# Query-state product of a linear-attention kernel as two row tiles

## The chip, the cores and the metric

The kernel runs on all 8 cores of one Trainium2 chip. Each core works on one of the 8 batch rows (4096 tokens of 1024 features) and nothing is exchanged between cores. The metric is the device time in microseconds of the slowest core. Three runs of the kernel before gave 1003.59, 1003.94 and 1004.97 us, median 1003.94.

## The reference, cut to what matters

```python
x = x + 0.5 * ffn(layernorm(x))      # ffn: fft, complex product, ifft, real part, bias
n = layernorm(x)
q = (n @ wq) split into 16 heads of 64;  k = v = n split likewise
attn = tril(q @ k^T) @ v             # per head, causal, no softmax
x = x + attn
x = x + 0.5 * ffn(layernorm(x))
```

The FFN is linear, so the kernel folds its transforms into one 1024x1024 matrix in a prologue. As the attention has no softmax, it is computed in chunks of 128 tokens: the output of chunk g is the masked score product within the chunk times v, plus q times the state S. S is the 64x64 sum of v^T v over all earlier chunks, one per head.

## The kernel before, in words

There are 32 chunks of 128 tokens, named g, worked in 16 pairs P. Within pair P the program calls a1 = 2P and b1 = 2P+1 the chunks in attention, a, b the two before (their second FFN, kind 3) and a2, b2 the two after (their first FFN, kind 1). Each engine has its own instruction stream, written out by hand in the order of the pairs; engines meet only through semaphores (a wait_ge holds everything behind it on that engine). Every product is done in two float16 planes, a rounded part (names with U or X) and a rest (V or Y).

For TensorE the order inside a pair is: FFN blocks and transposes of the neighbouring chunks, 8 query blocks (pe_query, results in ps_A), then alternately pe_score (masked scores of 8 heads, w = 0 or 1, to ps_T), FFN blocks as filling, pe_state (adds the chunk's v^T v to ps_S) and pe_value. pe_value(g, w) writes the attention output of heads 8w to 8w+7 into the single PSUM bank ps_B. If g > 0 it first adds q times the state (line 504), then the scores times v (line 515). The state of an even head and the odd one beside it lie in one 128x128 block of sU and sV, the even head in rows 0 to 63 and columns 0 to 63, the odd one in the other corner, with zeros elsewhere; so one matmul with K=128 and N=128 does two heads. Eight of them (four head pairs, two planes) stand in one call. GpSimd writes the zeros once (lines 361 to 364).

pe_score and pe_state use tile_position: two matmuls with 64 rows (score) or 64 columns (state) of the array each stand side by side.

VectorE and ScalarE follow TensorE. sc_state and ve_state (lines 750 and 988) copy ps_S to the planes sU, sV, in two operations of 64 partitions each. ve_att(g, w) (line 998) adds ps_B to half w of the residual row R and sums it for the mean; pe_value waits until the add before has freed ps_B (semaphore m_e[2]). After both adds, sc_var(3, g) on ScalarE makes mean and sum of squares, gp_rstd on GpSimd the power -1/2, ve_norm(3, g) on VectorE the normalized row nA, and pe_transpose(3, g) on TensorE reads that. gp_bias adds the FFN bias to R on GpSimd. ve_query and sc_query evict ps_A to qX and qY; ps_A[1] holds query blocks 4 to 7 in all pairs but the last (there it is ps_A[0]), and after that the FFN of b2.

Of the kernel before, what the change touches and what calls it, by code (L numbers as in the profile page):

```python
# [12 lines left out]
ALU = mybir.AluOpType  # L13
# [29 lines left out]
def build_program():  # L43
# [15 lines left out]
    with contextlib.ExitStack() as S0:  # L59
# [46 lines left out]
        m_bh = sem("m_bh")  # L106
        m_sz = sem("m_sz")

# [90 lines left out]
        vV = [E0(nc.sbuf_tensor("vV%d" % j, [128, 1024], F16)) for j in range(2)]  # L199
        sU = [E0(nc.sbuf_tensor("sU0", [128, 1024], F16))]  # L200
        sV = [E0(nc.sbuf_tensor("sV0", [128, 1024], F16))]
        wMY = E0(nc.sbuf_tensor("wMY", [128, 8192], F16))
# [6 lines left out]
        wQX = E0(nc.sbuf_tensor("wQX", [128, 8192], F16))  # L209
        sU.append(E0(nc.sbuf_tensor("sU1", [128, 1024], F16)))  # L210
        sV.append(E0(nc.sbuf_tensor("sV1", [128, 1024], F16)))
        E0(nc.sbuf_tensor("pad2", [128, 3072], F32))
        wQY = E0(nc.sbuf_tensor("wQY", [128, 8192], F16))
# [13 lines left out]
        def qbank(P, half):  # L227
            return 1 - half if P == NP - 1 else half

        def bank(i):  # L230
# [114 lines left out]
        @block.gpsimd  # L345
        def _(gp):
            gp.memset(s_ones[:, :], 1.0).then_inc(m_ones, 1)
            gp.memset(sexp[:, 0:1], -0.5).then_inc(m_exp, 1)
            gp.memset(sexp[:, 1:2], 0.5).then_inc(m_exp, 1)
            gp.wait_ge(m_exp, 2)  # L350
            gp_rstd(gp, 1, 0)
            gp_rstd(gp, 1, 1)
            gp_scales(gp, 0, 0.5)
            gp.wait_ge(m_bh, 1)
            gp.wait_ge(m_my, 2)
            gp_bias(gp, 1, 0)
            gp.wait_ge(m_my, 4)
            gp_bias(gp, 1, 1)
            gp_scales(gp, 1, 1.0 / QK)
            gp.wait_ge(m_v, 4)  # L360
            for j in range(2):
                gp.memset(sU[j][:, :], 0.0).then_inc(m_sz, 1)
                gp.memset(sV[j][:, :], 0.0).then_inc(m_sz, 1)
            gp_rstd(gp, 2, 0)
            for P in range(NP):
                a, b, a1, b1, a2, b2 = [2 * P - 2 + i for i in range(6)]
                gp_rstd(gp, 2, b1)
                if P < NP - 1:
# [31 lines left out]
        def pe_ffn(pe, k, g, a, parts):  # L400
            i = RPOS[k, g] % 3
            for part in parts:
# [12 lines left out]
                if part == 7:  # L415
                    last.then_inc(m_f[k], 1)

        def pe_ffn_halves(pe, g, a):
# [58 lines left out]
        def pe_state(pe, g):  # L477
            pe.wait_ge(m_vu, g + 1)
            pe.wait_ge(m_vv, g + 1)
            if g:  # L480
                pe.wait_ge(m_su, 2 * g)
                pe.wait_ge(m_sv, 2 * g)
            for p in range(NH // 2):
# [10 lines left out]
        def pe_value(pe, g, w):  # L494
            j = g % 2
            if g or w:
                pe.wait_ge(m_e[2], 2 * g + w)
            if g:
                pe.wait_ge(m_su, 2 * g)
                pe.wait_ge(m_sv, 2 * g)  # L500
                for p in range(4 * w, 4 * w + 4):
                    t0 = 256 * p + 128 * j
                    for n, (qq, ss) in enumerate(((qX, sU[j]), (qY, sV[j]))):
                        pe.matmul(ps_B[:, 128 * (p % 4):128 * (p % 4 + 1)], qq[:, t0:t0 + 128],  # L504
                                  ss[:, 128 * p:128 * (p + 1)],
                                  start=(p % 4 == 0 and n == 0), stop=False,
                                  skip_group_check=True)
            pe.wait_ge(m_vv, g + 1)
            pe.wait_ge(m_ay, 4 * (g // 2) + 2 * w + j + 1)
            for p in range(4 * w, 4 * w + 4):  # L510
                for half in range(2):
                    h = 2 * p + half
                    c0 = 1024 * w + 512 * half + 128 * (p % 4)
                    for n, (aa, vv) in enumerate(((sX, vU), (sY, vV))):
                        last = pe.matmul(ps_B[:, 64 * (h % 8):64 * (h % 8) + 64],  # L515
                                         aa[j][:, c0:c0 + 128],
                                         vv[j][:, 64 * h:64 * h + 64],
                                         start=(g == 0 and h % 8 == 0 and n == 0),
                                         stop=(h % 8 == 7 and n == 1), skip_group_check=True)
            last.then_inc(m_o, 1)  # L520

        @block.tensor
        def _(pe):
# [68 lines left out]
            for P in range(NP - 1):  # L592
# [157 lines left out]
        def sc_state(se, g):  # L750
            se.wait_ge(m_st, g + 1)
            if g:
                se.wait_ge(m_o, 2 * g)
            else:
                se.wait_ge(m_sz, 4)
            s4 = sU[(g + 1) % 2][:, :].rearrange("p (f h c) -> p f h c", h=2, c=64)
            for half in range(2):
                rows = slice(64 * half, 64 * half + 64)
                se.activation(s4[rows, :, half, :],
                              ps_S[rows, :].rearrange("p (f c) -> p f c", c=64),  # L760
                              AF.Copy, scale=1.0 / SPH).then_inc(m_su, 1)

        def sc_var(se, k, g):
# [6 lines left out]
            else:  # L770
                se.wait_ge(m_e[2], 2 * g + 2)
                se.activation(sqj[:, 0:2], m[:, 0:2], AF.Copy, scale=-1.0 / D,  # L772
                              accum_out=m[:, 2:3]).then_inc(m_mu[3], 1)
# [214 lines left out]
        def ve_state(ve, g):  # L988
            u4 = sU[(g + 1) % 2][:, :].rearrange("p (f h c) -> p f h c", h=2, c=64)
            v4 = sV[(g + 1) % 2][:, :].rearrange("p (f h c) -> p f h c", h=2, c=64)  # L990
            for half in range(2):
                rows = slice(64 * half, 64 * half + 64)
                ve.wait_ge(m_su, 2 * g + half + 1)
                ve.scalar_tensor_tensor(v4[rows, :, half, :], u4[rows, :, half, :], 1.0 - SPH,
                                        ps_S[rows, :].rearrange("p (f c) -> p f c", c=64),
                                        op0=ALU.mult, op1=ALU.add).then_inc(m_sv, 1)

        def ve_att(ve, g, w):
            r = R[g % NSLOT][:, 512 * w:512 * (w + 1)]
            ve.wait_ge(m_o, 2 * g + w + 1)  # L1000
            if g >= 2:
                ve.wait_ge(m_mu[3], g - 1)
            ve.scalar_tensor_tensor(r, ps_B[:, :], sc_(1, 4), r, op0=ALU.mult,
                                    op1=ALU.add, accum_out=mv[3][g % 2][:, w:w + 1]
                                    ).then_inc(m_e[2], 1)
# [67 lines left out]
        def _(ve):  # L1073
# [65 lines left out]
            for P in range(NP):  # L1139
# [57 lines left out]
                ve_state(ve, a1)  # L1197
                ve_att(ve, a1, 0)
                ve_score(ve, a1, 1)
                ve_mask(ve, b1, 1)  # L1200
                ve_att(ve, a1, 1)
                ve_score(ve, b1, 1)
                if more:
                    ve_ffn(ve, 1, a2, 0)
                    ve_att(ve, b1, 0)
                    ve.wait_ge(m_t[1], a2 + 1)
                    ve_norm(ve, 3, a1, nA[0])
                    ve_state(ve, b1)
                    ve.wait_ge(m_t[2], a1 + 1)
                    ve_norm(ve, 2, a2, n2[0])  # L1210
                    ve_att(ve, b1, 1)
                    ve_rest(ve, 3, a1)
                    ve.wait_ge(m_t[1], b2 + 1)
                    ve_norm(ve, 3, b1, nA[1])
                else:
                    ve_att(ve, b1, 0)
                    ve_norm(ve, 3, a1, nA[0])
                    ve_att(ve, b1, 1)
                    ve_ffn(ve, 3, b, 1)
                    ve_rest(ve, 3, a1)  # L1220
# [68 lines left out]
```

## Time and profile before

| | before |
|---|---|
| median of 3 runs | 1003.94 us |
| profiled execution, own time | 1001.72 us |
| its span (core 6, the slowest of 994.9 to 999.8) | 999.8 us |
| TensorE matmul busy | 944.1 us, 94%, 8660 instructions |
| VectorE busy | 711.8 us, 71% |
| ScalarE busy | 419.8 us, 42% |
| GpSimd busy | 234.9 us, 23% |
| granted TensorE clock, mean of core 6 | 0.989 |

Busy is the time in which at least one instruction of the engine is in progress. A timeline row begins with the start in us from the start of the span and the time from there to the end of the last instruction merged in it; x8 means eight instructions in a row. Matmuls overlap, so the duration of one is not what it costs. What TensorE spends on one is the distance between starts.

### The profile page before, as it was taken

Reading aid. Unit: us, or ns where it says so; the run is one execution under the profiler, and the core shown is the slowest. Engines: PE = TensorE matmul, PEld = TensorE weight load, DVE = VectorE, ACT = ScalarE, POOL = GpSimd, SP = SyncE. Lnnn points to the kernel's source line nnn. Section 1 sums busy time; section 2 is a strip of 40 time slices with the busy share of each in tenths; the row PEclk is TensorE's granted clock in tenths of the full one; section 3 lists DMA queues with packets and bytes.
Section 4 is the critical chain, followed back from the end, with each engine's and each line's share of the span. In section 5 each row is a group of like instructions: output and inputs, shape, how many; then the busy total and the mean of one; then the engine's idle time right before and its main releaser. Section 6 shows DMA issues by size and latency. Waiting matters only on the chain.

```text
span 999.8 us, 23088 instructions; the slowest of 8 cores (994.9 to 999.8 us)
## 1 busy us (share of the span) xinstructions
PE 944.1 (94%) x8660; PEld 639.1 (64%) x8660; DVE 711.8 (71%) x884; ACT 419.8 (42%) x614; POOL 234.9 (23%) x279
## 2 busy tenths in 40 slices
PE   1897699999999999999999999999999999999997
PEld 1685375757667576767576665757675666757574
DVE  5978868686777758586767777585857686775654
ACT  2665635252534335352525344352525343442522
POOL 0014023213130413232131403132221314031302
PEclk9998799999999999999999999999999999999999
DMA  9652200202020110102020101101020201000001
GB/s 274 216 163 90 85 2 2 85 2 85 2 79 9 43 43 23 64 2 86 2 85 2 71 16 43 43 23 64 2 86 2 85 3 65 22 23 23 1 23 64
DMA packets 14988, 52.46 MB, mean 52 GB/s; under 512 B 1569, under 2 KB 1825, under 8 KB 14881
## 3 DMA queue, kind: packets, MB, share of 16 engines
q1 hardware_dynamic: 14882, 51.00, 15.0%
q8 instruction: 72, 1.18, 0.5%
q14 instruction: 34, 0.28, 0.1%
HBM read 34.22 MB, written 16.78 MB: 51 GB/s over the span
## 4 chain that ended last, share of the span: by engine, by line
PE 84%; DVE 5%; issue 4%; ACT 4%; DMA 2%; SPq 0%; DVEq 0%; ACTq 0%; POOL 0%; POOLq 0%
PE ps_A L410 38%; PE ps_A L452 11%; PE ps_A L455 11%; PE ps_T L390 9%; PE ps_T L471 3%; PE ps_B L504 3%; PE ps_B L515 3%; PE ps_S L487 2%; PE ps_A L440 1%; DVE qY L961 1%; DMA tst<-tab 1%; ACT qX L738 1%; PE ps_all L538 1%; DMA wqA<-wq 1%; PE ps_all L540 1%
## 5 line engine op out<-in xcount | busy, mean ns | idle before, releaser
L410 PE MATMUL ps_A<-wMX,pU 128*128 128x512 f16 x976 | 226.0, 379 | 1.3 <-ACT pU L729 1.3
L410 PE MATMUL ps_A<-wMY,pV 128*128 128x512 f16 x976 | 226.2, 379 | 0.0
L343 POOL TENSOR_TENSOR R<-R,sbias 128x1024 f32<-128x1024 f32 x64 | 150.2, 2357 | 53.6 <-DVE nA L913 21.2
L410 PEld LDWEIGHTS ps_A<-wMX,pU 128*128 128x128 f16 x976 | 91.8, 98 | 101.2 <-issue 1.5
L410 PEld LDWEIGHTS ps_A<-wMY,pV 128*128 128x128 f16 x976 | 93.0, 98 | 98.7
L747 ACT ACTIVATE sX<-sM 128x1024 f16<-128x1024 f32 x64 | 67.6, 1057 | 191.2 <-DVE sM L974 140.3
L452 PE MATMUL ps_A<-qU,wQX 128*128 128x256 f16 x1024 | 134.6, 275 | 4.1 <-DVE qV L928 4.1
L961 DVE SCALAR_TENSOR_TENSOR qY<-ps_A,qX 128x512 f16<-128x512 f32 x64 | 44.3, 692 | 129.8 <-ACT qX L738 129.8
L335 POOL TENSOR_SCALAR rstd<-mv 128x1 f32<-128x1 f32 x64 | 12.3, 192 | 519.4 <-ACT sqj L775 519.3
L455 PE MATMUL ps_A<-qV,wQY 128*128 128x256 f16 x1024 | 133.6, 274 | 0.0
L452 PEld LDWEIGHTS ps_A<-qU,wQX 128*128 128x128 f16 x1024 | 98.1, 98 | 22.7 <-issue 4.9
L455 PEld LDWEIGHTS ps_A<-qV,wQY 128*128 128x128 f16 x1024 | 100.6, 98 | 12.1
L729 ACT ACTIVATE pU<-ps_T 128x1024 f16<-128x1024 f32 x64 | 65.5, 1023 | 93.2 <-PE ps_T L390 93.2
L933 DVE SCALAR_TENSOR_TENSOR pV<-pU,ps_T 128x1024 f16<-128x1024 f16 x64 | 78.1, 1221 | 21.5 <-ACT pU L729 21.5
L738 ACT ACTIVATE qX<-ps_A 128x512 f16<-128x512 f32 x64 | 37.6, 587 | 124.8 <-PE ps_A L455 124.8
L974 DVE TENSOR_TENSOR sM<-ps_T,smask 128x1024 f32<-128x1024 f32 x64 | 78.1, 1220 | 16.1 <-PE ps_T L471 16.1
L983 DVE SCALAR_TENSOR_TENSOR sY<-sX,sM 128x1024 f16<-128x1024 f16 x64 | 78.0, 1219 | 4.8 <-ACT sX L747 4.8
L775 ACT ACTIVATE sqj<-R,mv 128x1024 f32<-128x1024 f32 x64 | 73.5, 1149 | 6.7 <-ACT sqj L772 0.7
L390 PE MATMUL ps_T<-sid,nA 128*128 128x128 f32 x512 | 67.9, 276 | 5.2 <-DVE pV L933 5.1
L390 PEld LDWEIGHTS ps_T<-sid,nA 128*128 128x128 f32 x512 | 58.7, 143 | 11.7 <-issue 5.8
L718 ACT ACTIVATE qU<-ps_T 128x1024 f16<-128x1024 f32 x32 | 32.7, 1023 | 73.8 <-PE ps_T L390 73.8
L338 POOL TENSOR_TENSOR rstd<-rstd,sexp 128x1 f32<-128x1 f32 x96 | 57.0, 594 | 15.1 <-POOL rstd L335 0.9
(106 smaller groups left out, 1363.9 us busy)
## 6 DMA issues: line engine op xcount, KB each, us to landing
R<-x SPq DMA_DIRECT2D x32, 512.0 KB, 3.5
out<-R SPq DMA_DIRECT2D x31, 512.0 KB, 2.6
wqA<-wq SPq DMA_DIRECT2D x8, 512.0 KB, 7.0
wst<-wra SPq DMA_DIRECT2D x4, 512.0 KB, 10.5
wst<-wrb SPq DMA_DIRECT2D x4, 512.0 KB, 11.8
wst<-wia SPq DMA_DIRECT2D x4, 512.0 KB, 12.5
wst<-wib SPq DMA_DIRECT2D x4, 512.0 KB, 14.3
tst<-tab SPq DMA_DIRECT2D x2, 1024.0 KB, 14.3
```

Source lines behind the costliest of these rows:

```text
L338: gp.tensor_tensor(r2[:, 1:2], r2[:, 0:1], sexp[:, 0:1], op=ALU.pow).then_inc(m_rs[k], 1)
L343: gp.tensor_tensor(r[:, :], r[:, :], sbias[:, :], op=ALU.add).then_inc(m_b[k], 1)
L390: last = pe.matmul(ps_T[:, 128 * i:128 * (i + 1)], src[:, 128 * i:128 * (i + 1)], sid[:, :], is_transpose=True, start=(i % 4 == 0), stop=( ...
L410: last = pe.matmul(ps_A[a][:, 512 * h:512 * (h + 1)], plane[:, 128 * kb:128 * (kb + 1)], w[:, 1024 * kb + 512 * h:1024 * kb + 512 * (h + 1 ...
L452: pe.matmul(slot, tile128(wQX, kb, ob), qU[:, 256 * kb:256 * (kb + 1)], start=(kb == 0), stop=False)
L455: last = pe.matmul(slot, tile128(wQY, kb, ob), qV[:, 256 * kb:256 * (kb + 1)], start=False, stop=(kb == 7))
L729: se.activation(pU[i % 3][:, :], ps_T[:, :], AF.Copy, scale=1.0 / SPH).then_inc(m_pu[k], 1)
L747: se.activation(sX[g % 2][:, 1024 * w:1024 * (w + 1)], sM[n % 2][:, :], AF.Copy, scale=VA / VS).then_inc(m_ax, 1)
L775: se.activation(sqj[:, :], R[g % NSLOT][:, :], AF.Square, bias=m[:, 2:3], accum_out=m[:, 3:4]).then_inc(m_mv[k], 1)
L933: ve.scalar_tensor_tensor(pV[i][:, :], pU[i][:, :], 1.0 - SPH, ps_T[:, :], op0=ALU.mult, op1=ALU.add).then_inc(m_pv[k], 1)
L974: ve.tensor_tensor(sM[n % 2][:, :].rearrange("p (h q) -> p h q", q=128), src[:, :].rearrange("p (h q) -> p h q", q=128), smask[:, :].unsqu ...
L983: ve.scalar_tensor_tensor(sY[g % 2][:, 1024 * w:1024 * (w + 1)], sX[g % 2][:, 1024 * w:1024 * (w + 1)], -VS * VA, sM[n % 2][:, :], op0=ALU ...
```

## The change

1. The state planes sU and sV become dense: 128x512, even heads in rows 0 to 63 and odd heads in rows 64 to 127, as ps_S has them. sc_state and ve_state become one operation of 128 partitions each. The zero fill on GpSimd goes. Padding keeps the other buffers at their addresses.
2. The state product runs as two row tiles, each with K=64, N=64. Even heads go to ps_B, odd heads to the second half of the ps_A buffer that holds query blocks 4 to 7. The scores times v go to the same two banks by parity, so a bank is complete only after both calls w = 0 and w = 1.
3. ve_att takes a parity in place of a half: it waits for both value calls of the chunk and reads and writes R in pieces of 64 columns with a stride of 128. Its calls stand later in VectorE's order; for b1 the odd heads come first. pe_value waits for the adds only at w = 0.
4. As the FFN of b2 is gathered in ps_A[1], whose second half is now in use until the odd add of b1, pe_ffn_half does it by halves: first half with both planes, then the second half behind a wait for that add. In the last pair FFN part 7 moves ahead of value(b1,0), and the FFN of a1 waits for the odd add.
5. sc_var for kind 3 gets a wait for an earlier instruction of ScalarE, which writes the same scratch tile sqj.

```diff
+        def oddbank(g):
+            return qbank(g // 2, 1)
...
-            gp.wait_ge(m_v, 4)
-            for j in range(2):
-                gp.memset(sU[j][:, :], 0.0).then_inc(m_sz, 1)
-                gp.memset(sV[j][:, :], 0.0).then_inc(m_sz, 1)
...
+        def pe_ffn_half(pe, g, a, h, plane):
+            i = RPOS[1, g] % 3
+            pe.wait_ge((m_pu, m_pv)[plane][1], g + 1)
+            x, w = ((pU[i], wMX), (pV[i], wMY))[plane]
+            for kb in range(8):
+                last = pe.matmul(ps_A[a][:, 512 * h:512 * (h + 1)],
+                                 x[:, 128 * kb:128 * (kb + 1)],
+                                 w[:, 1024 * kb + 512 * h:1024 * kb + 512 * (h + 1)],
+                                 start=(plane == 0 and kb == 0), stop=(plane == 1 and kb == 7))
+            if h == 1 and plane == 1:
+                last.then_inc(m_f[1], 1)
...
         def pe_value(pe, g, w):
             j = g % 2
-            if g or w:
-                pe.wait_ge(m_e[2], 2 * g + w)
+            dst = (ps_B, ps_A[oddbank(g)][:, 512:1024])
+            if w == 0:
+                pe.wait_ge(m_px, 4 * (g // 2) + 4)
+                pe.wait_ge(m_py, 4 * (g // 2) + 4)
+                if g:
+                    pe.wait_ge(m_e[2], 2 * g)
             if g:
-                pe.wait_ge(m_su, 2 * g)
-                pe.wait_ge(m_sv, 2 * g)
+                pe.wait_ge(m_su, g)
+                pe.wait_ge(m_sv, g)
                 for p in range(4 * w, 4 * w + 4):
                     t0 = 256 * p + 128 * j
                     for n, (qq, ss) in enumerate(((qX, sU[j]), (qY, sV[j]))):
-                        pe.matmul(ps_B[:, 128 * (p % 4):128 * (p % 4 + 1)], qq[:, t0:t0 + 128],
-                                  ss[:, 128 * p:128 * (p + 1)],
-                                  start=(p % 4 == 0 and n == 0), stop=False,
-                                  skip_group_check=True)
+                        for half in range(2):
+                            rows = slice(64 * half, 64 * half + 64)
+                            pe.matmul(dst[half][:, 64 * p:64 * p + 64], qq[rows, t0:t0 + 128],
+                                      ss[rows, 64 * p:64 * p + 64],
+                                      start=(p == 0 and n == 0), stop=False,
+                                      tile_position=(64 * half, 0), skip_group_check=True)
...
-                        last = pe.matmul(ps_B[:, 64 * (h % 8):64 * (h % 8) + 64],
+                        last = pe.matmul(dst[half][:, 64 * p:64 * p + 64],
...
-                pe_ffn(pe, 1, b2, 1, range(2))
+                pe_ffn_half(pe, b2, 1, 0, 0)
                 pe_value(pe, b1, 1)
                 pe.wait_ge(m_ma, 4 * P + 4)
                 pe_transpose(pe, 3, a1, nA[0])
-                pe_ffn(pe, 1, b2, 1, range(2, 6))
+                pe_ffn_half(pe, b2, 1, 0, 1)
+                pe.wait_ge(m_e[2], 2 * b1 + 1)
+                pe_ffn_half(pe, b2, 1, 1, 0)
                 pe_t_read(pe, 3, a1)
                 pe_transpose(pe, 2, a2, n2[0])
-                pe_ffn(pe, 1, b2, 1, range(6, 8))
+                pe_ffn_half(pe, b2, 1, 1, 1)
...
-            pe_ffn(pe, 3, b, 1, (6,))
+            pe_ffn(pe, 3, b, 1, (6, 7))
             pe_value(pe, b1, 0)
-            pe_ffn(pe, 3, b, 1, (7,))
             pe_value(pe, b1, 1)
             pe.wait_ge(m_ma, 4 * P + 4)
             pe_transpose(pe, 3, a1, nA[0])
-            pe.wait_ge(m_px, 4 * NP)
-            pe.wait_ge(m_py, 4 * NP)
+            pe.wait_ge(m_e[2], 2 * b1 + 1)
...
         def ve_state(ve, g):
+            ve.wait_ge(m_su, g + 1)
+            ve.scalar_tensor_tensor(sV[(g + 1) % 2][:, :], sU[(g + 1) % 2][:, :], 1.0 - SPH,
+                                    ps_S[:, :], op0=ALU.mult, op1=ALU.add).then_inc(m_sv, 1)
...
+        def ve_att(ve, g, half):
+            r = R[g % NSLOT][:, :].rearrange("q (p h c) -> q p h c", h=2, c=64)[:, :, half, :]
+            src = (ps_B, ps_A[oddbank(g)][:, 512:1024])[half]
+            ve.wait_ge(m_o, 2 * g + 2)
...
                 ve_state(ve, a1)
-                ve_att(ve, a1, 0)
                 ve_score(ve, a1, 1)
                 ve_mask(ve, b1, 1)
+                ve_att(ve, a1, 0)
                 ve_att(ve, a1, 1)
                 ve_score(ve, b1, 1)
                 if more:
                     ve_ffn(ve, 1, a2, 0)
-                    ve_att(ve, b1, 0)
                     ve.wait_ge(m_t[1], a2 + 1)
                     ve_norm(ve, 3, a1, nA[0])
                     ve_state(ve, b1)
+                    ve_att(ve, b1, 1)
+                    ve_att(ve, b1, 0)
                     ve.wait_ge(m_t[2], a1 + 1)
                     ve_norm(ve, 2, a2, n2[0])
-                    ve_att(ve, b1, 1)
```

## Rows read from the trace of the kernel before

**Rows 1.** The page: span, and busy us, share and instructions of each engine.
```profile
span 999.8 us, 23088 instructions; the slowest of 8 cores (994.9 to 999.8 us)
PE 944.1 (94%) x8660; PEld 639.1 (64%) x8660; DVE 711.8 (71%) x884; ACT 419.8 (42%) x614; POOL 234.9 (23%) x279
```

**Rows 2.** Waits of TensorE, whole run: waiter, releaser, us in total, times, longest.
```profile
PE ps_T L471 <- DVE qY L961: 7.6, 16, 1.5
...
PE ps_B L504 <- DVE R L1003: 0.9, 2, 0.4
```

**Rows 3.** Groups by form: busy us and mean ns; then idle before.
```profile
L961 DVE SCALAR_TENSOR_TENSOR qY<-ps_A,qX 128x512 f16<-128x512 f32 x64 | 44.3, 692 | 129.8 <-ACT qX L738 129.8
L994 DVE SCALAR_TENSOR_TENSOR sV<-sU,ps_S 64x512 f16<-64x512 f16 x62 | 42.2, 681 | 1.0
...
L759 ACT ACTIVATE sU<-ps_S 64x512 f16<-64x512 f32 x62 | 36.4, 588 | 1.1
...
L504 PE MATMUL ps_B<-sU,qX 128*128 128x128 f16 x248 | 34.5, 220 | 1.0 <-DVE R L1003 0.9
```

**Rows 4.** Timeline of TensorE around a score product: start, us, what.
```profile
521.39 1.04 PE L452 MATMUL ps_A<-qU,wQX 128*128 128x256 f16 x8
522.26 1.04 PE L455 MATMUL ps_A<-qV,wQY 128*128 128x256 f16 x8
...
523.30 0.23 PE L471 MATMUL ps_T<-qY,qV 64*128 64x128 f16 x2
...
523.63 0.23 PE L471 MATMUL ps_T<-qY,qV 64*128 64x128 f16 x2
523.80 1.05 PE L452 MATMUL ps_A<-qU,wQX 128*128 128x256 f16 x8
```

**Rows 5.** Timeline of TensorE around a state update.
```profile
528.84 1.04 PE L455 MATMUL ps_A<-qV,wQY 128*128 128x256 f16 x8
...
529.86 0.20 PE L487 MATMUL ps_S<-vV 128*64 128x64 f16 x2
...
530.30 0.20 PE L487 MATMUL ps_S<-vV 128*64 128x64 f16 x2
530.43 1.90 PE L410 MATMUL ps_A<-wMX,pU 128*128 128x512 f16 x8
```

**Rows 6.** Timeline of TensorE, state product and the product behind it.
```profile
535.01 0.22 PE L504 MATMUL ps_B<-sU,qX 128*128 128x128 f16 x1
...
535.46 0.19 PE L515 MATMUL ps_B<-vU,sX 128*128 128x64 f16 x1
535.49 0.19 PE L515 MATMUL ps_B<-vV,sY 128*128 128x64 f16 x1
```

**Rows 7.** Timelines of four engines, from the adds of a1 to the transposes.
```profile
539.58 0.75 DVE L1003 SCALAR_TENSOR_TENSOR R<-ps_B,scal,R 128x512 f32<-128x512 f32 x1 [0.27 <-PE ps_B L515]
540.25 0.08 DVE L1003 DVE_READ_ACCUMULATOR R<-ps_B,scal,R 128x1 f32 x1
...
541.67 0.23 PE L504 MATMUL ps_B<-sU,qX 128*128 128x128 f16 x1
...
542.62 0.55 POOL L338 TENSOR_TENSOR rstd<-rstd,sexp 128x1 f32<-128x1 f32 x1
...
543.63 0.81 DVE L917 TENSOR_SCALAR nA<-R,mv,rstd 128x1024 f32<-128x1024 f32 x1
...
545.24 1.07 PE L390 MATMUL ps_T<-sid,nA 128*128 128x128 f32 x8
...
546.07 0.81 DVE L917 TENSOR_SCALAR n<-R,mv,rstd 128x1024 f32<-128x1024 f32 x1 [0.31 <-POOL rstd L338]
...
549.60 1.04 PE L390 MATMUL ps_T<-sid,n 128*128 128x128 f32 x8
```

**Rows 8.** Timelines of VectorE and TensorE in the last pair.
```profile
978.14 0.81 DVE L917 TENSOR_SCALAR nA<-R,mv,rstd 128x1024 f32<-128x1024 f32 x1 [0.55 <-POOL rstd L338]
...
979.10 1.06 PE L390 MATMUL ps_T<-sid,nA 128*128 128x128 f32 x8
```

More of the change, by code:

```diff
@@ L106, in build_program @@
         m_bh = sem("m_bh")
-        m_sz = sem("m_sz")
         m_dx = [sem("m_dx%d" % i) for i in range(NSLOT)]
@@ L199, in build_program @@
         vV = [E0(nc.sbuf_tensor("vV%d" % j, [128, 1024], F16)) for j in range(2)]
-        sU = [E0(nc.sbuf_tensor("sU0", [128, 1024], F16))]
-        sV = [E0(nc.sbuf_tensor("sV0", [128, 1024], F16))]
+        sU = [E0(nc.sbuf_tensor("sU0", [128, 512], F16))]
+        sV = [E0(nc.sbuf_tensor("sV0", [128, 512], F16))]
+        E0(nc.sbuf_tensor("pad6", [128, 512], F32))
         wMY = E0(nc.sbuf_tensor("wMY", [128, 8192], F16))
@@ L209, in build_program @@
         wQX = E0(nc.sbuf_tensor("wQX", [128, 8192], F16))
-        sU.append(E0(nc.sbuf_tensor("sU1", [128, 1024], F16)))
-        sV.append(E0(nc.sbuf_tensor("sV1", [128, 1024], F16)))
-        E0(nc.sbuf_tensor("pad2", [128, 3072], F32))
+        sU.append(E0(nc.sbuf_tensor("sU1", [128, 512], F16)))
+        sV.append(E0(nc.sbuf_tensor("sV1", [128, 512], F16)))
+        E0(nc.sbuf_tensor("pad2", [128, 3584], F32))
         wQY = E0(nc.sbuf_tensor("wQY", [128, 8192], F16))
@@ L495, in pe_value @@
             j = g % 2
-            if g or w:
-                pe.wait_ge(m_e[2], 2 * g + w)
+            dst = (ps_B, ps_A[oddbank(g)][:, 512:1024])
[4 more added lines that the diff above has]
+                    pe.wait_ge(m_e[2], 2 * g)
             if g:
-                pe.wait_ge(m_su, 2 * g)
-                pe.wait_ge(m_sv, 2 * g)
+                pe.wait_ge(m_su, g)
+                pe.wait_ge(m_sv, g)
                 for p in range(4 * w, 4 * w + 4):
@@ L514, in pe_value @@
                     for n, (aa, vv) in enumerate(((sX, vU), (sY, vV))):
-                        last = pe.matmul(ps_B[:, 64 * (h % 8):64 * (h % 8) + 64],
+                        last = pe.matmul(dst[half][:, 64 * p:64 * p + 64],
                                          aa[j][:, c0:c0 + 128],
                                          vv[j][:, 64 * h:64 * h + 64],
-                                         start=(g == 0 and h % 8 == 0 and n == 0),
-                                         stop=(h % 8 == 7 and n == 1), skip_group_check=True)
+                                         start=(g == 0 and p == 0 and n == 0),
+                                         stop=(n == 1), skip_group_check=True)
             last.then_inc(m_o, 1)
@@ L753, in sc_state @@
                 se.wait_ge(m_o, 2 * g)
[L754 to L761, printed above, removed]
+            se.activation(sU[(g + 1) % 2][:, :], ps_S[:, :], AF.Copy,
+                          scale=1.0 / SPH).then_inc(m_su, 1)
         def sc_var(se, k, g):
@@ L771, in sc_var @@
                 se.wait_ge(m_e[2], 2 * g + 2)
+                if g < NG - 1:
+                    se.wait_ge(m_mv[2], g + 2)
+                else:
+                    se.wait_ge(m_mv[3], g)
                 se.activation(sqj[:, 0:2], m[:, 0:2], AF.Copy, scale=-1.0 / D,
@@ L988, in ve_state @@
         def ve_state(ve, g):
[L989 to L1000, printed above, removed]
+            ve.wait_ge(m_su, g + 1)
[5 more added lines that the diff above has]
+            ve.wait_ge(m_o, 2 * g + 2)
             if g >= 2:
                 ve.wait_ge(m_mu[3], g - 1)
-            ve.scalar_tensor_tensor(r, ps_B[:, :], sc_(1, 4), r, op0=ALU.mult,
-                                    op1=ALU.add, accum_out=mv[3][g % 2][:, w:w + 1]
+            ve.scalar_tensor_tensor(r, src[:, :].rearrange("q (p c) -> q p c", c=64), sc_(1, 4),
+                                    r, op0=ALU.mult, op1=ALU.add,
+                                    accum_out=mv[3][g % 2][:, half:half + 1]
                                     ).then_inc(m_e[2], 1)
@@ L1215, in _ @@
                 else:
-                    ve_att(ve, b1, 0)
                     ve_norm(ve, 3, a1, nA[0])
                     ve_att(ve, b1, 1)
+                    ve_att(ve, b1, 0)
                     ve_ffn(ve, 3, b, 1)
```

## The prediction

> **What bounds the kernel now.** I read the page's engine table first. TensorE's matmuls are busy 94% of a 999.8 us span, VectorE 71%, ScalarE 42% [rows 1]; the DMA queues hardly matter. Then the waits of TensorE: over the whole run it waited 7.6 us, in 16 pieces, for the query rest qY ahead of a score product, and 0.9 us, in 2 pieces, for a residual add to free ps_B ahead of a state product [rows 2]. So TensorE's own instruction stream sets the time, and other engines set it only where one of their results comes later than TensorE's turn. A matmul's duration in the groups view is a latency (219 ns for one state product, [rows 3]); what a matmul costs TensorE is the distance from its start to the next start. Therefore I priced everything from starts in the timeline.
>
> The program's own time in the profiled execution is 1001.72 us, 1.9 above its span; the median of the runs is 1003.94, 2.2 above that. I work out a difference on the profiled execution and add it to the median.
>
> **The state product, removed form.** One pe_value call with a state holds 8 matmuls of K=128, N=128, from 535.01 to the first intra-chunk matmul at 535.46: 0.45 us, 0.056 each [rows 6]. Half of every such product is multiplication with the zero blocks of sU and sV. There are 248+248 such matmuls [rows 3], thus 62 calls.
>
> **The new form.** 8 pairs of K=64, N=64 matmuls on row tiles 0 and 64. Two costs:
>
> (a) *The pair.* No row shows a row-tiled pair of N=64. Nearest rows: the score product is row-tiled with N=128, its pairs start 0.33/6 = 0.055 apart [rows 4] (two matmuls in the time of 128 columns, so the tiles do run side by side). The state update is column-tiled with N=64, and its pairs start 0.44/14 = 0.031 apart [rows 5]. One untiled matmul of N=64 takes 0.03 (535.46 to 535.49, [rows 6]). Lower end 0.029, upper end 0.056 (no gain from the shorter N). I take 0.032, from the state update, which has the same N and the same two loads per pair. The new operation differs from it in loading 128 columns of weights instead of 64, but 128 columns are loaded for every matmul of the 0.03 stream in [rows 6] too.
>
> (b) *The change of tiling.* Before the score block the 8 query matmuls start at 522.26 and the next 8 at 523.80: 1.54 us, of which the first 8 take 0.87 (as from 521.39 to 522.26, 0.109 each), so the block takes 0.67. Its 8 pairs are 0.45. So 0.22 goes into entering and leaving the row-tiled form [rows 4]. The state update gives the same: 528.84 to 530.43 is 1.59, less 0.87 and less 16 x 0.032 = 0.51, is 0.21 [rows 5]. I take 0.215 for in and out, half of it for one switch.
>
> Of the 62 calls, 47 follow full-width matmuls (FFN, or the previous value product). New: 8 x 0.032 + 0.215 = 0.471; old 0.448; +0.023 each, +1.1 us. The other 15 (head of value(b1,0), right behind pe_state in all pairs but the last) already pay one switch out of the column-tiled form. There the new form adds one switch, 0.108, if going from column to row tiles costs like the others (no row shows it; between 0 and 0.215): 0.256 + 0.108 - 0.448 = -0.084, -1.3 us. Sum -0.2 us; with pairs of 0.029 it is -1.8, with 0.056 it is 47 x 0.215 + 15 x 0.108 = +11.7.
>
> The page "TensorE: Matmul & The Clock Gate" of the Trainium skill (Back-to-back issue gap) puts N of 1 to 64 at a floor of some 25 ns from start to start, and "TensorEngine Tiling (Array Packing)" of the Trainium skill (Instruction Overhead) warns: "Don't take tiling factor from a dimension that's already small". That speaks against this change, which halves N from 128 to 64 and doubles the matmuls. By that floor a pair would cost 0.050 instead of 0.032 and the sum would be 47 x 0.167 + 15 x 0.060 = +8.7 instead of -0.2. The state update contradicts it as a floor for tiled matmuls: two starts in every 0.031 us [rows 5].
>
> **VectorE and ScalarE.** ve_state goes from 62 operations of 681 ns on 64 partitions to 31 on 128 partitions, sc_state from 62 of 588 ns likewise [rows 3]. A 128x512 rest costs 692 ns (qY, [rows 3]), so VectorE sheds 42.2 - 21.5 = 21 us and ScalarE 18 us. I cost both at nothing: neither engine's load bounds. The 7.6 us of waits for qY [rows 2] stay, because that rest hangs on the query matmuls just before it, and ve_state comes behind it in VectorE's order. The memsets leave GpSimd while it waits anyway: nothing (0 to 0.1). The residual adds keep 512 elements per partition and only change stride: nothing, bounded by 0 and, say, a third more (0.25 each; the rival below prices it). pe_ffn_half issues the same 32 matmuls and the same 32 loads in another order: nothing.
>
> **The waits moved.** Both residual adds of a chunk now wait for both value products. In the steady pair shown, the add of a1 behind value(a1,1) starts at 539.58 [rows 7]. Now att(a1,0) starts there and att(a1,1) at 540.25, where that one's sum is read out, 0.67 later; it ends 541.0.
> - TensorE's value(b1,0) waits for both. Its turn is 541.67 [rows 7]: 0.6 to spare, nothing. Its intra-chunk score rest and the m_px, m_py waits were met long before (pe_score of the same P asked for the same counts).
> - The variance chain (ScalarE's mean and squares, GpSimd's power) starts 0.67 later: the power ends 543.84 instead of 543.17 [rows 7], and norm(3,a1) on VectorE can start about 0.1 behind it, 543.95. Before, it started at 543.63, held by the add of b1 ahead of it; that add is now behind. In the tail a norm started at 978.14 and the transpose that reads it at 979.10, 0.96 later [rows 8]; so the transpose could start at 544.91, and its turn is 545.24 [rows 7], some 0.06 earlier with the cheaper call behind pe_state. About 0.27 us is left. Nothing, but this is the tightest place.
> - att(b1,1) and att(b1,0) now stand ahead of norm(2,a2): it starts at about 546.9 instead of 546.07, and the transpose is due at 549.60 [rows 7]. Nothing. On GpSimd gp_bias(3,a1) and, queued behind it, gp_rstd(3,b1) move by the same 0.8; VectorE's norm(3,b1) and what is queued behind it follow by 0.8 at most. I take nothing for it; should it not be absorbed, it is rival 2 at a later transpose.
> - The second half of ps_A[1] is free for TensorE once att(b1,1) ends, about 546.3. pe_ffn_half(h=1) has its turn past the middle between the transposes of 545.24 and 549.60 [rows 7], about 547.8. Nothing.
> - sc_var's new wait is for an instruction earlier on ScalarE itself: nothing.
>
> **The last pair.** Here FFN part 7 moves ahead of value(b1,0), and the two waits of 0.45 us for ps_B [rows 2] go, as each parity has its own bank. But the end does not follow from them. The transpose of a1 at 979.10 starts just when norm(3,a1), which waited for GpSimd, allows it [rows 8], and this chain again starts a residual add later. TensorE is done with its value products by about 978.1 and then waits; the transpose, pU and the last FFN blocks move by +0.7 us. What was late from ps_B is now late from the variance.
>
> Sum: +1.1 - 1.3 + 0.7 = +0.5 us, 1004.4 us. About 0.2% (2.0 us) is what a measurement of this kernel can tell from no change, so I forecast no change. Its own range, from pairs of 0.029 to 0.036, is 1002.8 to 1006.
>
> **Rivals.**
> 1. *Pairs no faster than the score's, or bound by two issues* (0.050 to 0.056). For it: no row has a row-tiled pair faster than 0.055. Against it: that spacing is just the 128 columns, and tiled pairs of N=64 run at 0.031. +8.7+0.7 to +11.7+0.7: 1013.3 to 1016.3. Chance 0.10 (the rule quoted above is in it).
> 2. *The variance chain becomes the bound in every pair*: slower. Place: transpose(3,a1). It decides from 0.27 us on. If the two strided adds took 0.25 more each, the chain is 0.5 later, 0.23 x 15 = +3.5, in all 1007.9; with a full microsecond 15 x 0.73 = +11. For it: the margin is the thinnest of the period, and the tail shows the same chain binding. Against it: the strides are over whole 256-byte pieces, and the chain is made of four measured durations. Chance 0.17.
> 3. *Changing from column to row tiles is free* and pairs take 0.029: 47 x -0.001 + 15 x (0.232 - 0.448) = -3.3, +0.7 for the tail: 1001.3. For it: both are tiled forms. Against it: leaving the state update for full width costs like leaving the score. Chance 0.13.
> The likeliest case has the remaining 0.60.
>
> **Numbers.** Faster by over 0.2%: rival 3 and a little of the main case, 0.17. Within: 0.55. Slower: rivals 1 and 2, 0.28. The range goes from rival 3 to a middling rival 2, 1001.2 to 1009.0, leaving out rival 1 and the far part of rival 2.
>
> **What would show it.** 992 state-product matmuls in place of 496; pair starts 0.032 apart (rival 1: 0.05 or more); first pair to first intra-chunk matmul some 0.35 us, and 0.1 lost ahead of the first pair. VectorE busy about 691 us, ScalarE about 402. Between value(b1,1) and transpose(3,a1) no gap in the pairs before the last (rival 2: a wait for VectorE's nA, 15 times), and one gap over 1 us in the last pair. The waits for ps_B gone, the 7.6 us for qY unchanged. Wrong is the forecast if the time moves by over 2 us.

## The result, and the profile after

The changed kernel took 1005.86 us in the median of 13 runs, the kernel before 1003.31 in 13 runs beside it. Leaving disturbed runs out, the ratio is 1.0022 (95% interval 1.0014 to 1.0030), so 1.4 to 3.0 us slower, 2.2 at the middle. The forecast was 1004.4 us, 0.5 us over the kernel before, and "no change", with 2 us as the limit: the time is 1.5 us above the forecast, and the move of 2.2 us lies at that limit, with an interval that reaches to both sides of it. That the kernel became slower at all is clear of the noise.

The page of the changed kernel, first its span and engine line, then two groups by form:

```profile
span 1004.1 us, 24089 instructions; the slowest of 8 cores (999.8 to 1004.1 us)
PE 946.0 (94%) x9156; PEld 627.6 (63%) x9156; DVE 687.3 (68%) x853; ACT 399.8 (40%) x583; POOL 232.0 (23%) x275
...
L1006 DVE SCALAR_TENSOR_TENSOR sV<-sU,ps_S 128x512 f16<-128x512 f16 x31 | 21.0, 678 | 0.0
L772 ACT ACTIVATE sU<-ps_S 128x512 f16<-128x512 f32 x31 | 18.1, 583 | 0.0
```

Against [rows 1] and [rows 3]: 496 matmuls more on TensorE, 24 us less on VectorE and 20 us less on ScalarE. One operation on 128 partitions takes 678 ns where one on 64 took 681. An add with the stride of 128 takes what it took before (748 to 749 ns against 750). Of all this relief at most a part of the 0.5 us of the first pair, below, reached the time of the run.

TensorE's waits of the changed kernel (waiter, releaser, us, times, longest), to be read beside [rows 2]:

```profile
PE ps_T L483 <- DVE qY L977: 7.6, 16, 1.5
...
PE ps_T L390 <- DVE nA L933: 1.7, 1, 1.7
```

The waits for the query rest are unchanged and those of ps_B for VectorE are gone. One wait is new, for nA, in the last pair.

To find the place of a difference I took the starts of the pe_state blocks as marks on all 8 cores (medians or ranges over the cores):

| stretch | before | after |
|---|---|---|
| state a1 of the first pair to that of the second | 54.4 to 54.5 us | 53.96 us |
| one later pair (median of 14) | 55.10 us | 55.10 to 55.12 us |
| state a1 of the last pair but one to that of the last | 48.9 us | 49.02 to 49.08 us |
| last state to the last matmul | 31.40 to 31.41 us | 33.3 to 33.7 us |

So the first pair gained 0.5 to 0.6 us and the last stretch lost 1.9 to 2.3 us. A typical pair between them costs what it cost before; all 14 together lost 0.3 to 0.4 us, of which 0.12 to 0.18 stand in the last of them, from the last pair but one to the last. The sum, +1.7 to +2.2 us on the eight cores, lies within the measured interval. Ahead of the first state (140 to 147 us) the cores differ by several us in every execution, so I read nothing from that stretch.

Timeline of the changed kernel's TensorE from a state update to the products behind it (start, us, what):

```profile
543.22 0.20 PE L499 MATMUL ps_S<-vV 128*64 128x64 f16 x2
543.47 0.19 PE L522 MATMUL ps_B<-sU,qX 64*128 64x64 f16 x1
543.47 0.20 PE L522 MATMUL ps_A<-sU,qX 64*128 64x64 f16 x1
543.49 0.19 PE L522 MATMUL ps_B<-sV,qY 64*128 64x64 f16 x1
543.51 0.19 PE L522 MATMUL ps_A<-sV,qY 64*128 64x64 f16 x1
543.52 0.19 PE L522 MATMUL ps_B<-sU,qX 64*128 64x64 f16 x1
...
543.67 0.19 PE L522 MATMUL ps_B<-sV,qY 64*128 64x64 f16 x1
543.68 0.19 PE L522 MATMUL ps_A<-sV,qY 64*128 64x64 f16 x1
543.81 0.20 PE L533 MATMUL ps_B<-vU,sX 128*128 128x64 f16 x1
```

The pairs start 0.029 apart (543.49 to 543.67 is six pairs), so the row tiles do run side by side at N=64. Where a row merges two matmuls (x2), its time is the start of the first, 0.01 ahead of the second; the distances behind a block are counted from the second. The first pair starts 0.239 behind the last state matmul, where the old product started 0.129 behind it (both are medians of 15 such places; 541.67 in [rows 7] is one of them before the change). Behind the last pair 0.123 pass before the next matmul.

In the last pair, VectorE and GpSimd, then TensorE:

```profile
980.21 0.55 POOL L342 TENSOR_TENSOR rstd<-rstd,sexp 128x1 f32<-128x1 f32 x1
...
980.87 0.81 DVE L933 TENSOR_SCALAR nA<-R,mv,rstd 128x1024 f32<-128x1024 f32 x1 [1.86 <-POOL rstd L342]
...
981.82 1.06 PE L390 MATMUL ps_T<-sid,nA 128*128 128x128 f32 x8 [1.70 <-DVE nA L933]
984.21 5.30 PE L410 MATMUL ps_A<-wMX,pU 128*128 128x512 f16 x16 [1.32 <-ACT pU L747]
989.34 1.04 PE L390 MATMUL ps_T<-sid,nA 128*128 128x128 f32 x8
```

The transpose starts 0.95 behind the start of the norm, where [rows 8] has 0.96; it waited for it 1.70 us. Then comes what was not forecast: the 16 FFN matmuls take 5.30 us, where before the change they took 3.61:

```profile
981.48 3.61 PE L410 MATMUL ps_A<-wMX,pU 128*128 128x512 f16 x16 [1.32 <-ACT pU L729]
```

Windows of the changed kernel's core 6 (length; busy time of TensorE's matmuls, of its weight loads, of VectorE, ScalarE and GpSimd; granted clock; DMA share and GB/s), and below them one of the kernel before over the same block:

```profile
981.80:984.20 2.40, 1.06 (x8) 0.87 (x9) 2.40 (x6) 1.16 (x3) 2.36 (x1) 1.00 0.00 0
984.20:987.50 3.30, 3.29 (x8) 1.17 (x9) 1.90 (x3) 1.29 (x3) 0.74 (x2) 0.52 0.41 159
987.50:989.50 2.00, 2.00 (x11) 1.03 (x10) 0.11 (x1) 0.00 (x0) 1.75 (x1) 0.94 0.02 8
```

```profile
981.40:985.00 3.60, 3.52 (x16) 1.50 (x17) 2.03 (x2) 1.36 (x4) 0.79 (x3) 1.00 0.36 146
```

TensorE was granted half clock (1.2 instead of 2.4 GHz) for 3.3 us, just after some 4 us in which it had been busy for little more than the transpose. The page "TensorE: Matmul & The Clock Gate" of the Trainium skill (HAM oscillation) describes a matmul kernel in which TensorE's waits for data bring the half clock back, so that the matmuls behind each wait start slow. The trace agrees in kind: behind waits of 1.70 and 1.32 us, with 8 transposes between them, this block took 1.7 us more.

### The profile page after: what moved, and what is told of

Read it like the earlier page. It is cut to its first block, busy times and chain, and to the rows that moved or that the text cites. A ratio compares the mean times of both kernels' runs of the same rounds, so it can differ in the third digit from the quotient of the medians.

```text
span 1004.1 us, 24089 instructions; the slowest of 8 cores (999.8 to 1004.1 us)
## 1 busy us (share of the span) xinstructions
PE 946.0 (94%) x9156; PEld 627.6 (63%) x9156; DVE 687.3 (68%) x853; ACT 399.8 (40%) x583; POOL 232.0 (23%) x275
## 4 chain that ended last, share of the span: by engine, by line
PE 82%; DVE 5%; issue 4%; ACT 4%; DMA 3%; SPq 0%; POOL 0%; DVEq 0%; ACTq 0%; POOLq 0%
PE ps_A L410 29%; PE ps_A L464 11%; PE ps_A L467 11%; PE ps_A L423 10%; PE ps_T L390 8%; PE ps_T L483 4%; DMA wst<-wib 3%; PE ps_B L533 2%; PE ps_S L499 2%; PE ps_B L522 2%; PE ps_A L533 1%; PE ps_A L452 1%; DVE qY L977 1%; ACT qX L756 1%; DMA wqA<-wq 1%
## 5 line engine op out<-in xcount | busy, mean ns | idle before, releaser
L410 PE MATMUL ps_A<-wMX,pU 128*128 128x512 f16 x736 | 171.0, 382 | 1.3 <-ACT pU L747 1.3
L410 PE MATMUL ps_A<-wMY,pV 128*128 128x512 f16 x736 | 169.3, 379 | 0.0
L410 PEld LDWEIGHTS ps_A<-wMX,pU 128*128 128x128 f16 x736 | 69.7, 98 | 81.0 <-issue 3.8
L410 PEld LDWEIGHTS ps_A<-wMY,pV 128*128 128x128 f16 x736 | 69.6, 98 | 74.0
L933 DVE TENSOR_SCALAR nA<-R,mv,rstd 128x1024 f32<-128x1024 f32 x32 | 26.0, 813 | 51.4 <-POOL rstd L342 51.4
```

What stands on the lines that cost most here:

```text
L410: last = pe.matmul(ps_A[a][:, 512 * h:512 * (h + 1)], plane[:, 128 * kb:128 * (kb + 1)], w[:, 1024 * kb + 512 * h:1024 * kb + 512 * (h + 1 ...
```

## The experiments

Theory at the start: the state product as a whole call costs the same (streaming halved, a way in and out of the tiled form added); the loss is the tail, 0.7 us from the later variance chain and 1.6 from the clock. Rivals: the row-tiled matmuls themselves, a wait behind pe_state, the DMA in the tail.

**e1, the last pair's filling moved.**

```diff
-            pe_ffn(pe, 3, b, 1, (6, 7))
+            pe_ffn(pe, 3, b, 1, (6,))
             pe_value(pe, b1, 0)
             pe_value(pe, b1, 1)
+            pe_ffn(pe, 3, b, 1, (7,))
```

> Last pair only: FFN part 7 goes behind value(b1,1) instead of ahead of value(b1,0), nothing else. Theory (the tail lost 0.7 us to the later variance chain and 1.7 us to 16 FFN matmuls at the granted clock 0.5 that followed TensorE's gaps): the transpose of a1 still starts where norm(3,a1) allows it, but the gap ahead of it is 1.0 us instead of 1.9 and the clock stays at 1.0; the last 16-matmul FFN block behind it takes 3.6 us instead of 5.3, the tail from the last pe_state to the end is 1.7 us shorter. Time against the kernel before within 0.1%. Rival (the slow block is a matter of the block itself or of the DMA beside it, not of what TensorE did before): it stays at 5.3 us and the time at +0.2%.

Measured 1.0015 (1.0005 to 1.0025), where a time within 0.1% was expected. The last stretch was 32.13 us on four cores and 33.67 to 33.70 on the other four. One kernel shows both. Core 0 and core 2, the FFN block:

```profile
978.65 3.61 PE L410 MATMUL ps_A<-wMX,pU 128*128 128x512 f16 x16 [1.32 <-ACT pU L748]
```

```profile
982.80:986.00 3.20, 3.20 (x8) 1.16 (x9) 1.80 (x3) 1.28 (x3) 0.74 (x2) 0.52 0.40 160
```

The block took 3.61 us at clock 1.00 on core 0 and ran at clock 0.52 on core 2 (5.30 us). Both cores had the chunk's DMA beside it (154 and 160 GB/s), and so had the kernel before (146 GB/s at clock 1.00), so the DMA is not what slows it. The expectation missed in one point: the gap was not shortened. Without part 7 ahead of it, value(b1,0) waited 1.2 us for the residual add (core 2), and 0.7 us were left ahead of the transpose; together the same 1.9. The time is set by the slowest of 8 cores, so half of the cores at full clock help little.

**e2, twice the changes of tiling.** In pe_value the loops over four head pairs become two rounds over two:

```diff
+            for h0 in (0, 2):
...
-                for p in range(4 * w, 4 * w + 4):
+                    for p in range(4 * w + h0, 4 * w + h0 + 2):
```

> Each value call is cut in two: state product of two head pairs, their scores times v, state product of the other two, their scores times v. The same matmuls, twice the changes between row tiles and full width. Theory (a way in and out of the row-tiled form costs 0.21 us whatever stands in it): +0.21 us in each of 62 calls, 13 us more than the changed kernel, 1.5% over the kernel before; pairs stay 0.029 apart. Rival (the price of the new form lies in its matmuls, and a switch is cheap when the next weights are loaded early): under 3 us more.

Measured 1.0141 (1.0126 to 1.0157), a pair 55.96 us instead of 55.10: +0.86, or 0.214 for each of the four calls. That is the price taken in the prediction (0.215). The matmuls are the same, so the rival falls. (The times of e2 contain a half clock in the tail too, on six of the eight cores; the price is read from the pairs in the middle.)

**e3, the state update moved away from the state product.**

```diff
                 pe_value(pe, a1, 1)
-                pe_ffn(pe, 1, a2, 0, range(6, 8))
                 pe_state(pe, b1)
+                pe_ffn(pe, 1, a2, 0, range(6, 8))
                 pe_value(pe, b1, 0)
```

> pe_state(b1) goes ahead of the two FFN parts instead of right ahead of value(b1,0), in all pairs but the last. Theory (going from column to row tiles costs two switches, as if by way of full width, so the two tiled blocks gain nothing by standing side by side): the two arrangements cost the same, the period of a pair stays at 55.1 us within 0.05, time as the changed kernel within 1 us. Rival (the 0.24 us ahead of the state product there is a wait for a semaphore, for instance the residual adds): it goes, the block behind the FFN parts costs what the others cost and the period falls by 0.1 us, 1.5 us in all.

Measured 1.0010 (1.0001 to 1.0019), period 55.10. As the theory said, but it does not prove it: a saving of 0.11 and a new switch of 0.10 would look the same. e5 shows that this is what happened. The two waits stand behind FFN matmuls here and cost nothing, and the state product pays its own way in. The ratio is 0.0012 under the changed kernel's, which the period doesn't explain; the intervals overlap.

**e4, one block of state product per chunk.** A new pe_carry(g) holds the 16 pairs of matmuls; pe_value keeps only the scores times v.

```diff
                 pe_score(pe, a1, 1)
+                pe_carry(pe, a1)
                 pe_ffn(pe, 1, a2, 0, range(2, 4))
...
                 pe_state(pe, b1)
+                pe_carry(pe, b1)
                 pe_value(pe, b1, 0)
```

> The state product of all 8 head pairs of a chunk stands in one block: for a1 right behind pe_score(a1,1), which is row-tiled too, for b1 ahead of value(b1,0). The same matmuls as in the changed kernel. Theory (0.21 us per way in and out, nothing between two blocks in the same tiling): a1 saves both its ways in and out, b1 one of two: 3 x 0.21 = 0.64 us in each of 15 pairs and as much in the last, some 10 us less than the changed kernel, 8 us (0.8%) under the kernel before, period 54.5 us. Rival (each matmul's own cost decides): no change.

Measured 0.9967 (0.9955 to 0.9979), 1000.16 us. Faster than both kernels, but only 3.3 us under the kernel before, where 8 were expected: the period fell by 0.37 us, not 0.64, and the last stretch grew to 34.4 to 34.7 us, with a half clock on all 8 cores that lasted about twice as long as in the changed kernel. Timeline of TensorE where the block of a1 follows the score:

```profile
528.41 0.23 PE L483 MATMUL ps_T<-qX,qU 64*128 64x128 f16 x2
528.46 0.24 PE L483 MATMUL ps_T<-qY,qV 64*128 64x128 f16 x2
528.68 0.19 PE L521 MATMUL ps_B<-sU,qX 64*128 64x64 f16 x1
```

Score pairs are 0.055 apart, yet 0.22 us pass before the next tiled pair, though the tiling doesn't change. The same 0.24 stands behind pe_state. At both places five waits stand in TensorE's queue, all of them met, behind short matmuls. That gave a new theory: it is the waits.

**e5, the changed kernel without two waits.** Three of the five are left.

```diff
             if w == 0:
-                pe.wait_ge(m_px, 4 * (g // 2) + 4)
-                pe.wait_ge(m_py, 4 * (g // 2) + 4)
                 if g:
                     pe.wait_ge(m_e[2], 2 * g)
```

> The changed kernel without the two waits for m_px and m_py that it adds at the head of pe_value(g, 0); pe_score of the same chunk has waited for the same counts, so nothing else alters. Theory W (the 0.239 us from the last matmul of pe_state(b1) to the first of the state product, 0.11 more than before the change, is TensorE working through its queue of waits, which short matmuls ahead don't hide): the distance falls to about 0.13, period 54.99 instead of 55.10 us, 1.7 us less in all; behind FFN matmuls the distance stays at 0.312. Theory S (column to row tiles costs two switches): it stays at 0.239, no change of time.

Measured 1.0006 (0.9995 to 1.0017); period 54.99 us, 0.11 less. The same place in its timeline:

```profile
541.19 0.20 PE L499 MATMUL ps_S<-vV 128*64 128x64 f16 x2
541.33 0.20 PE L520 MATMUL ps_B<-sU,qX 64*128 64x64 f16 x1
```

0.128 instead of 0.239, and behind FFN matmuls the distance stayed at 0.312. Theory W holds: going straight from column to row tiles costs one switch, not two. The last pair's arrangement is that of the changed kernel, and so are its waits (1.70 and 1.32 us), yet the last stretch was 32.13 us on three cores, 33.69 on one and 34.6 on four, on which the half clock again lasted about twice as long (on core 0 the mean granted clock is 0.54 over 977 to 984 us). There it cost 2.5 us.

**e6, the one-block kernel with one wait.**

```diff
         def pe_carry(pe, g):
-            pe.wait_ge(m_px, 4 * (g // 2) + 4)
-            pe.wait_ge(m_py, 4 * (g // 2) + 4)
             pe.wait_ge(m_e[2], 2 * g)
-            pe.wait_ge(m_su, g)
-            pe.wait_ge(m_sv, g)
```

(and the two waits of pe_value.)

> The one-block kernel (state product of a whole chunk in one block, a1's right behind the row-tiled score) with only one wait left ahead of the block, for the residual adds; the other four were met earlier on TensorE itself. In the one-block kernel the block of a1 started 0.22 us behind the score, where 0.04 was expected. Theory W (waits): it falls to 0.06 or less and that of b1 from 0.239 to 0.13, together 0.27 us in each of 15 pairs, 4 us less than the one-block kernel (996 us). Theory S (a block cannot follow a tiled block without a switch, whatever the tiling): no change, 1000 us.

Measured 0.9913 (0.9899 to 0.9927), 994.78 us, where 996 was expected; period 54.38, 0.35 less than e4 where 0.27 was expected. The last stretch is 32.9 to 33.6 us, 0.9 to 1.7 us shorter than e4's on each core, and the half clock there is the shorter one again. The block now follows the score as if it were part of it:

```profile
529.77 0.24 PE L483 MATMUL ps_T<-qX,qU 64*128 64x128 f16 x2
529.83 0.24 PE L483 MATMUL ps_T<-qY,qV 64*128 64x128 f16 x2
529.88 0.19 PE L517 MATMUL ps_B<-sU,qX 64*128 64x64 f16 x1
```

**e7, the last pair arranged for the chain.**

```diff
-            pe_ffn(pe, 3, b, 1, range(4, 6))
+            pe_ffn(pe, 3, b, 1, (4,))
             pe_value(pe, a1, 1)
-            pe_ffn(pe, 3, b, 1, (6, 7))
+            pe_ffn(pe, 3, b, 1, (5, 6))
             pe_carry(pe, b1)
             pe_value(pe, b1, 0)
             pe_value(pe, b1, 1)
+            pe_ffn(pe, 3, b, 1, (7,))
```

> As the one-block kernel with one wait, and in the last pair value(a1,1) goes ahead of FFN part 5 and FFN part 7 behind value(b1,1). Theory: the variance chain of a1 starts 0.9 us earlier, the transpose follows, and TensorE has about 1.2 us less without work ahead of it, so the FFN block behind runs at full clock on more cores: from the last pe_state to the last matmul 31.3 to 31.7 us where the clock holds (34.4 in the one-block kernel), time 2 to 3 us under its parent. Rival (the half clock comes in any case): 33 us, time 1 us under.

Measured 0.9904 (0.9890 to 0.9917), 993.97 us. The last stretch was 30.96 us on two cores and 32.4 to 32.5 on six, again two levels, 1.4 to 1.6 us apart. Its parent e6 had 32.9 to 33.6. The wait ahead of the transpose fell from 2.04 to 1.11 us, so the chain gave what was expected and the clock mostly did not: the time fell by 0.8 us instead of 2 to 3.

**e8, the kernel before with the two waits added.** In pe_value, at w = 0:

```diff
+                pe.wait_ge(m_px, 4 * (g // 2) + 4)
+                pe.wait_ge(m_py, 4 * (g // 2) + 4)
```

> The kernel before with the two waits for m_px and m_py added at the head of pe_value(g, 0), where they are met already; no other edit. Theory W: from pe_state(b1) to the state product 0.24 us instead of 0.129, +1.7 us in all. Theory S: 0.129 stays, no change of time.

Measured 1.0011 (1.0001 to 1.0022); period 55.19 instead of 55.10. Its timeline:

```profile
543.28 0.20 PE L487 MATMUL ps_S<-vV 128*64 128x64 f16 x2
543.53 0.22 PE L507 MATMUL ps_B<-sU,qX 128*128 128x128 f16 x1
```

The 0.239 appears with the untiled product too. So the two waits added to three are its cause, in either form.

**e9, spare matmuls in the tail of the changed kernel.**

```diff
+            pe_spare(pe, 8)      # 128x512 into ps_S
             pe.wait_ge(m_ma, 4 * P + 4)
             pe_transpose(pe, 3, a1, nA[0])
+            pe_spare(pe, 5)
             pe.wait_ge(m_e[2], 2 * b1 + 1)
```

> The changed kernel, with spare matmuls in the last pair alone (128x512, of weights by weights, into ps_S, which nothing reads any more): 8 between value(b1,1) and the transpose of a1, 5 between the transpose and the FFN of a1. They fill 1.7 of the 1.9 us and 1.1 of the 1.3 us in which TensorE had nothing there; the results are the same. Theory C (the FFN block behind runs at half clock because TensorE stood nearly idle ahead of it): the clock stays at 1.0 on all 8 cores, the block of 16 takes 3.6 us instead of 5.3, and from the last pe_state to the last matmul it is 32.1 us on every core instead of 33.3 to 33.7; time 1.6 us under the changed kernel, +0.05% against the kernel before. Rival (the clock falls there on its own, or the DMA of the chunk's output slows the block): 33.7 us, no change.

Measured 1.0008 (0.9995 to 1.0021). On this chip both kernels took 20 us longer than on the others: in the profiled execution of e9 the granted clock of four cores was 0.81 from 130 to 264 us, and 1.00 on the rest. That is far ahead of the tail. The gain against the changed kernel (1.0022) is inside the intervals, so it is read from the traces. The last stretch was 32.12 to 32.13 us on all 8 cores. TensorE of core 2:

```profile
975.14 1.89 PE L542 MATMUL ps_S<-wMX 128*128 128x512 f16 x8
977.00 1.07 PE L390 MATMUL ps_T<-sid,nA 128*128 128x128 f32 x8
977.90 1.24 PE L542 MATMUL ps_S<-wMX 128*128 128x512 f16 x5
979.39 3.61 PE L410 MATMUL ps_A<-wMX,pU 128*128 128x512 f16 x16 [0.24 <-ACT pU L754]
```

The transpose and the FFN block still stand where norm and pU allow them, but the block takes 3.61 us. No half clock is left in this stretch on any core, as in the kernel before. So the idle time was what brought it, and in the changed kernel it cost 1.2 to 1.6 us on each core (33.3 to 33.7 against 32.1).

**e10, the same in e7 (5 and 5 spare matmuls).**

```diff
             pe_ffn(pe, 3, b, 1, (7,))
+            pe_spare(pe, 5)
             pe.wait_ge(m_ma, 4 * P + 4)
             pe_transpose(pe, 3, a1, nA[0])
+            pe_spare(pe, 5)
```

> The kernel with one block per chunk, one wait and the rearranged last pair, plus 5 and 5 spare matmuls at the same two places. Theory C: 31.0 us from the last pe_state to the last matmul on every core (its parent had that on two cores, 32.5 on six); 1.5 us under its parent, about 992.5 us, 1.1% under the kernel before. Rival: as its parent, 994.0 us.

Measured 0.9896 (0.9870 to 0.9921) on the chip of e9: 1014.05 us beside 1024.11, about 1% less. The last stretch was 30.96 to 30.97 us on all cores. Against e7 (0.9904) the gain is inside the intervals of the times, though plain in the traces. e4, e6, e7 and e10 beat both kernels, the last three by about 1%.

## Why the prediction was right or wrong

- *The pair of row-tiled matmuls*: taken at 0.032, it is 0.029. Rival 1 (0.050 to 0.056) is out, and so is, for tiled matmuls, the floor that the prediction quotes from the Trainium skill: 16 of them start within 0.22 us.
- *The way in and out*: taken at 0.215, e2 gives 0.214. In the changed kernel the way in behind an FFN matmul costs 0.096 and the way out 0.094, with 0.01 more in the matmuls behind. A call behind FFN matmuls costs 1.128 us from the matmul ahead of it to the one behind it, before and after. The term of +1.1 us was 0: the 0.023 us of a call is the 0.003 us by which each of its 8 pairs was priced too high. (The sum for pairs of 0.029 in the prediction is -1.7, not -1.8, and its own range is 1003.0 to 1006.4, not 1002.8 to 1006.)
- *The calls behind pe_state*: the term of -1.3 us was +0.1. The switch from column to row tiles was priced rightly: without the added waits such a call is 0.11 us cheaper than before (e5), where 0.084 was forecast (0.108 with pairs of 0.029). The step that failed is "the m_px, m_py waits were met long before". They were, and I costed them at nothing; the two that the change adds to three cost 0.11 us where only short matmuls stand ahead (e5, e8), 1.7 us in the 15 pairs. Behind FFN matmuls they do cost nothing.
- *The two errors cancel, and that is luck*: the pairs were priced 1.5 us too high, the waits 1.7 us too low. Forecast for the calls was -0.2; measured +0.3 to +0.4 for the 14 pairs after the first, of which the calls behind pe_state explain 0.1. Where the rest arises is not shown.
- *The last pair*: +0.7 forecast, +1.9 to +2.3 measured. The chain was right: the transpose waited for nA, and in e9 and on the cores of e1, e3 and e5 that kept the full clock the stretch is 32.13 us, 0.72 more than before. The failed step is the one behind it, that the last FFN blocks move by the delay of the chain and by nothing else. TensorE's idle time ahead of them brought the half clock, 1.2 to 1.6 us more. The sum has no term for the granted clock. In the kernel before it was 1.00 in this stretch, on all 8 cores; there the wait of 1.32 us ahead of the FFN block was the same, but ahead of the transpose stood two waits of 0.45 us, 2.4 us apart, in place of one of 1.70.
- *The first pair*: -0.5 us, not forecast. Before the change, TensorE waited there for sY of a1 ahead of the scores times v, and these started 0.35 us later than they do now:

```profile
152.84 0.19 PE L515 MATMUL ps_B<-vU,sX 128*128 128x64 f16 x1 [0.19 <-DVE sY L983]
```

  Now ve_state takes one operation less ahead of that rest and the add stands behind it, and the rest comes in time. So VectorE's relief may have been worth something here, where I had costed it at nothing; no run separates it from the moved add. The other 0.13 to 0.23 us lay ahead of the state product of value(b1,1), which no longer waits for the add of value(b1,0); that this wait was the cause is not shown.
- *The margins of the moved waits* held: no wait for nA in the 15 pairs before the last, so rival 2 is out except where it had been seen, in the last pair. In the pair of [rows 7] the transpose has 0.29 us left (0.44 from the end of the norm to its start, where 0.15 is the least, as in the last pair); 0.27 was forecast. In one pair (transpose at 491.83 on core 6) nothing is left. Rival 3 (free switch) is out by e5's 0.128.
- The size of the whole was off by 1.5 us, about what the clock cost; the 0.5 us that the first pair gained and the 0.5 us by which the other pairs missed offset each other. That the forecast came so near is in part luck.

What stays open: which cores of one kernel get the half clock in the tail, and for how long. With the same arrangement of the last pair and waits of the same length it came on all eight cores of the changed kernel, on six in e3 and on five in e5, four of these for about twice as long; in e1 on four. Each of these counts, that of e9 too, is from one execution.

## What to carry to other kernels

Halving the width of a tiled product pays only for what it saves beyond one way in and out of the tiling, here 0.2 us; so gather the tiled blocks and set them behind others in the same tiling, with few waits between (e6: 0.7 us of a 55 us pair, half of it from the waits; 0.9% of the time in all). A wait that is surely met was free here behind long matmuls, but five of them in a row behind short ones cost 0.11 to 0.18 us more than one, so leave out those that an earlier wait of the same engine implies. Where a chain of other engines leaves TensorE idle near the end, look at the granted clock behind the gap and keep the gap filled.

## What the runs showed of the hardware that I had not expected

- Two met waits more on TensorE add 0.11 us behind matmuls 0.03 apart, in both kernels (0.129 to 0.239), and nothing behind 128x512 matmuls (0.312 with and without them). The price is not one per wait: from pe_state to the state product it is 0.128 with one wait (e6) and with three (e5), 0.239 with five; from score to state product 0.036 with one (e6), 0.213 with five (e4, median of 15).
- Column to row tiles costs one switch (0.128 from start to start, as from column tiles to full width); score to state product, both row-tiled, costs none (0.036 in e6).
- Around the transpose of the last pair TensorE was idle for 2.4 to 3.4 us, in two or three waits. Behind them the granted clock fell to 0.5 on all 8 cores of the changed kernel, on four to six of 8 in e1, e2, e3, e5 and e7, and on all in e4 and e6. In the changed kernel it made 16 matmuls of 128x512 take 5.3 us instead of 3.6. 13 spare matmuls in those waits (10 in e10) kept it at 1.0 on every core.
